# Differential attention in a vision tower: the first softmax's 1/sum moved behind the value product

## What was changed

The first softmax's rows are left without their 1/sum. The second one's factor is multiplied by sum1 instead (`relate`), so that a slot takes one operation on VectorE, and the output of the value product is multiplied by 1/sum1 in `put`; for that, GpSimd widens 1/sum1 to one column per channel (`widen`), and TensorE turns it in the free third part of the last transposed tile. The tails share rows between heads, so they keep both factors: their first product goes from VectorE to GpSimd (`scale_tails`). The values reach SBUF in three copies rather than five, with the zeros now in the weights. Value products are issued for two strips at a time, alternating between them.

```diff
-PVS = HP + 1
+PVS = HP // 2 + 1
...
@@ GpSimd @@
+            def widen(b):
+                wait_count(pool, s_rel, STEPS - 1, b, STEPS - 1, met=s_const)
+                wait_count(pool, s_te, FLIPS, b - 1, FLIPS, met=s_const)
+                pool.tensor_copy(ix[:, :, :], rcp[:, 0, 0:H].unsqueeze(2).broadcast_to([128, H, HD])).then_inc(s_ix, 1)
+
+            def scale_tails(b, j):
+                wait_count(pool, s_fac, STEPS, b, j + 1, met=s_const)
+                for s, t in enumerate(slots_of(j)):
+                    if t >= H:
+                        pool.tensor_scalar(prob[:, j, 1, s, :], prob[:, j, 1, s, :], rcp[:, 1, t:t + 1], 1.0,
+                                           ALU.mult, ALU.mult).then_inc(s_sc, 1)
+
             def body(b, i, u):
-                if not (isinstance(b, int) and b + 2 >= B):
+                more = not (isinstance(b, int) and b + 2 >= B)
+                scale_tails(b, 2)
+                widen(b)
+                if more:
                     fetch(b + 2, u)
                     spread(b + 2, u)
+                scale_tails(b, 3)
+                if more:
                     wrap(b + 2, u)
...
@@ TensorE @@
                 pe.matmul(bx[:, 0:D], xc[u][:, 0:KA], w[:, 4, :], start=True, stop=True)
-                pe.matmul(bx[0:KBP, D:2 * D], xc[u][:, KA:], w[:, 4, :], start=True, stop=True)
-                pe.matmul(bx[KBP:, D:2 * D], xc[u][:, KA:], w[:, 4, :], start=True, stop=True).then_inc(s_v, 1)
+                pe.matmul(bx[0:KBP, D:2 * D + 2 * HD], xc[u][:, KA:], wv[:, 0, :], start=True, stop=True)
+                pe.matmul(bx[KBP:, D:2 * D], xc[u][:, KA:], wv[:, 1, 0:D], start=True, stop=True).then_inc(s_v, 1)
...
+                    if k == FLIPS - 1:
+                        wait_count(pe, s_ix, 1, b, 1)
+                        ins = pe.matmul(bt[k % 2][:, 2 * 128:3 * 128], ix[:, :, :].rearrange("p h d -> p (h d)"),
+                                        ident[0][:, :], start=True, stop=True)
...
-                    out = bo[32 * g:32 * g + 32, 0:KA]
+                    pair = [(k, bo[32 * k:32 * k + 32, 0:KA]) for k in (g, g + 1)]
                     for o in range(2):
-                        pe.matmul(out, va[u][:, g, o, :], flip[:, g, 2 * o, :], start=o == 0, stop=False)
-                    ins = pe.matmul(out, vb[u][:, g, :], flip[:, g, 1, :], start=False, stop=True)
+                        for k, out in pair:
+                            pe.matmul(out, va_of(u, k, o), flip[:, k, 2 * o, :], start=o == 0, stop=False)
+                    for k, out in pair:
+                        ins = pe.matmul(out, vb[u][:, k, :], flip[:, k, 1, :], start=False, stop=True)
...
                     turn(b - 1, 3)
-                    weigh(b - 1, 1 - u, 3)
+                    weigh(b - 1, 1 - u, 2)
...
                 turn(b, 1)
-                weigh(b, u, 0)
...
                 turn(b, 2)
-                weigh(b, u, 1)
-                weigh(b, u, 2)
+                weigh(b, u, 0)
...
@@ ScalarE, evict @@
-                    n = 3 * 128 if 2 * k + 1 < SLOTS else 2 * 128
-                    act.activation(flip[:, k, :, :].rearrange("p c q -> p (c q)")[:, 0:n], bt[k % 2][:, 0:n], ACT.Copy)\
+                    act.activation(flip[:, k, :, :].rearrange("p c q -> p (c q)"), bt[k % 2][:, 0:3 * 128], ACT.Copy)\
...
@@ VectorE @@
+            def relate(b, j):
+                lo, hi = UNIT * j, min(UNIT * (j + 1), H)
+                if lo < hi:
+                    wait_count(dve, s_fac, STEPS, b, j + 1)
+                    dve.tensor_tensor(rcp[:, 1, lo:hi], rcp[:, 1, lo:hi], rsum[:, 0, lo:hi], ALU.mult).then_inc(s_rel, 1)
...
             def combine(b, j):
-                wait_count(dve, s_fac, STEPS, b, j + 1)
-                for s, t in enumerate(slots_of(j)):
-                    dve.tensor_scalar(prob[:, j, 1, s, :], prob[:, j, 1, s, :], rcp[:, 1, t:t + 1], None, ALU.mult)\
-                        .then_inc(s_sc, 1)
+                if j < STEPS - 1:
+                    wait_count(dve, s_rel, STEPS - 1, b, j + 1)
                 wait_count(dve, s_t, FLIPS, b - 1, slots_of(j)[-1] // 2 + 1)
                 for s, t in enumerate(slots_of(j)):
                     at = ODD * (t % 2)
-                    wait_count(dve, s_sc, SLOTS, b, t + 1)
-                    ins = dve.scalar_tensor_tensor(out=att[:, t // 2, at:at + NT], in0=prob[:, j, 0, s, :],
-                                                   scalar=rcp[:, 0, t:t + 1], in1=prob[:, j, 1, s, :],
+                    plain, scaled, factor = prob[:, j, 0, s, :], prob[:, j, 1, s, :], rcp[:, 1, t:t + 1]
+                    if t >= H:
+                        wait_count(dve, s_sc, len(TAILS), b, t - H + 1)
+                        plain, scaled, factor = scaled, plain, rcp[:, 0, t:t + 1]
+                    ins = dve.scalar_tensor_tensor(out=att[:, t // 2, at:at + NT], in0=scaled, scalar=factor, in1=plain,
                                                    op0=ALU.mult, op1=ALU.add)
...
             def put(b):
                 wait_count(dve, s_pv, PVS, b, PVS)
-                dve.tensor_copy(xt[:, ds(b * NT, NT)], bo[:, 0:NT]).then_inc(s_o, 1)
+                wait_count(dve, s_te, FLIPS, b, FLIPS)
+                dve.tensor_tensor(xt[:, ds(b * NT, KA)], bo[:, 0:KA], flip[:, FLIPS - 1, 2, :], ALU.mult)
+                dve.tensor_copy(xt[:, ds(b * NT + KA, KB)], bo[:, KA:NT]).then_inc(s_o, 1)
```

More of the change, by code:

```diff
@@ L583, in attention_phase @@
         flip = sb("flip", [128, FLIPS, 3, 128])
-        va = [sb(f"va{u}", [128, HP, 2, 2 * HD]) for u in range(2)]
+        wv = sb("wv", [128, 2, D + 2 * HD])
+        va = [sb(f"va{u}", [128, HP, 2, 3 * HD]) for u in range(2)]
         vb = [sb(f"vb{u}", [128, HP, 2 * HD]) for u in range(2)]
         vc = [sb(f"vc{u}", [128, 96]) for u in range(2)]
+        ix = sb("ix", [128, H, HD])
         bx = ps("bx", [128, 512])
@@ L593, in attention_phase @@
         s_zero = sem("zero")
+        s_wv = sem("wv")
         s_lam = sem("lam")
@@ L605, in attention_phase @@
         s_fac = sem("fac")
+        s_rel = sem("rel")
+        s_ix = sem("ix")
         s_sc = sem("sc")
@@ L623, in _ @@
             for u in range(2):
-                for t in (xc[u][:, NT:], qm[u][:, :, H:, :], va[u][:, :, :, :], vb[u][:, :, :], vc[u][:, :]):
+                for t in (xc[u][:, NT:], qm[u][:, :, H:, :], va[u][:, :, :, :], vc[u][:, :]):
                     pool.memset(t, 0.0)
+            pool.memset(wv[:, :, :], 0.0)
             ins = pool.memset(att[:, :, :], 0.0)
@@ L629, in _ @@
             pool.wait_ge(s_const, CONST)
+            pairs = w[:, 4, :].rearrange("p (g o d) -> p g o d", g=HP, o=2)
+            for o in range(2):
+                pool.tensor_copy(wv[:, o, 0:D].rearrange("p (g o d) -> p g o d", g=HP, o=2)[:, :, o, :], pairs[:, :, o, :])
+            pool.tensor_copy(wv[:, 0, D:], w[:, 4, D - 2 * HD:]).then_inc(s_wv, 1)
             def fetch(b, u):
@@ L669, in _ @@
             pe.wait_ge(s_zero, 1)
+            pe.wait_ge(s_wv, 1)
             def queries(b, u):
@@ L713, in turn, with va_of @@
                         ins = pe.transpose(bt[k % 2][:, c * 128:(c + 1) * 128], att[:, k, col:col + 128], ident[0][:, :])
+                    if k == FLIPS - 1:
+                        wait_count(pe, s_ix, 1, b, 1)
+                        ins = pe.matmul(bt[k % 2][:, 2 * 128:3 * 128], ix[:, :, :].rearrange("p h d -> p (h d)"),
+                                        ident[0][:, :], start=True, stop=True)
                     ins.then_inc(s_t, 1)
+            def va_of(u, g, o):
+                return va[u][:, g, :, :].rearrange("p o d -> p (o d)")[:, 32 * o:32 * o + 32]
             def weigh(b, u, g):
-                wait_count(pe, s_te, FLIPS, b, g + 1 if g < HP else FLIPS)
+                wait_count(pe, s_te, FLIPS, b, g + 2 if g < HP else FLIPS)
                 if g == 0:
@@ L732, in weigh @@
                             at = KB * TAILS[i].index(2 * g + o)
-                            pe.matmul(out, va[u][:, g, o, :], flip[:, HP + i // 2, 2 * (i % 2), at:at + KB],
+                            pe.matmul(out, va_of(u, g, o), flip[:, HP + i // 2, 2 * (i % 2), at:at + KB],
                                       start=o == 0, stop=False)
@@ L783, in _ @@
             turn(B - 1, 3)
-            weigh(B - 1, 1, 3)
+            weigh(B - 1, 1, 2)
             weigh(B - 1, 1, HP)
@@ L809, in values @@
                 wait_count(act, s_pv, PVS, b - 2, PVS)
[L810 to L816, removed]
+                act.activation(va[u][:, :, :, 0:HD], bx[:, 0:D].rearrange("p (g o d) -> p g o d", g=HP, o=2), ACT.Copy)
+                act.activation(vb[u][:, :, :].rearrange("p g c -> p (g c)"), bx[:, D:2 * D], ACT.Copy)
+                act.activation(vc[u][0:KBP, :].rearrange("p (o c) -> p o c", o=2)[:, :, 0:HD],
+                               bx[0:KBP, 2 * D:2 * D + 2 * HD].rearrange("p (o d) -> p o d", o=2),
+                               ACT.Copy).then_inc(s_ve, 1)
```

(8 more changed lines are left out.)

## The computation

```python
q1, k1, q2, k2, v = (heads(...) for ...)      # 8 heads of 16 channels, 169 tokens
a1 = softmax(q1 @ k1.T / 4)                   # b, h, 169, 169
a2 = softmax(q2 @ k2.T / 4)
attn = a1 - lam * a2                          # lam: one number per head
o = attn @ v
```

## Baseline

| What | Value |
|---|---|
| timed runs, median | 1931.53 us |
| span of the profiled execution, first to last instruction | 1924.0 us |
| TensorE busy, of the span | 1444.6 us (75%) |
| VectorE busy | 1485.6 us (77%) |
| ScalarE busy | 1175.2 us (61%) |
| GpSimd busy | 1000.8 us (52%) |
| 560 to 840 us (attention): TensorE busy | 280.00 of 280 us |
| the same: VectorE, ScalarE, GpSimd | 277.91, 243.79, 123.10 us |
| the same: granted TensorE clock, as a share | 1.00 |

### Profiler output for the unedited kernel

How to read it: one execution, slowest core, us unless ns; L and a number is a source line. 1 busy time by engine, 2 the same in 40 slices (tenths; PEclk the granted TensorE clock), 3 DMA queues, 4 the chain that set the end, 5 groups by cost and what they waited for, 6 DMA issues and landing times. The chain is left out here.

```text
span 1924.0 us, 46187 instructions
## 1 busy us (share of the span) xinstructions
PE 1444.6 (75%) x11607; PEld 1285.8 (67%) x11607; DVE 1485.6 (77%) x4944; ACT 1175.2 (61%) x4747; POOL 1000.8 (52%) x1208
## 2 busy tenths in 40 slices
PE   4786669999999999999999998434332139999600
PEld 3776658888888888888888887323332128888500
DVE  4998929999999999999999998766675613333267
ACT  3567548888888888888888887211221027766400
POOL 2444344454443443544434432187878747777553
PEclk7988869999999999999999999555555569999855
DMA  4110000000000000000000000211111213333276
GB/s 143 59 44 17 1 8 2 1 0 0 0 0 0 0 0 0 0 0 0 0 0 0 0 0 5 91 35 38 37 36 36 59 44 102 101 93 97 67 178 163
DMA packets 70147, 70.11 MB, mean 36 GB/s; under 512 B 12597, under 2 KB 60810, under 8 KB 69952
## 3 DMA queue, kind: packets, MB, share of 16 engines
q1 hardware_dynamic: 46616, 41.57, 7.8%
q0 software_dynamic: 12544, 22.29, 3.9%
q10 hardware_dynamic: 10920, 5.54, 1.1%
HBM read 40.43 MB, written 29.88 MB: 37 GB/s over the span
## 5 line engine op out<-in xcount | busy, mean ns | idle before, releaser
L824 ACT ACTIVATE a_prob<-a_bs,a_nmax 128x169 f32<-128x169 f32 x1408 | 546.4, 419 | 115.3 <-DVE a_nmax L881 113.7
L639 POOL TENSOR_TENSOR a_qm<-a_qf,a_hmask 128x1024 f32<-128x1024 f32 x128 | 248.5, 1942 | 492.8 <-ACT a_qf L796 492.8
L700 PE MATMUL a_bs<-a_kf,a_qm 128*128 128x169 f32 x2816 | 473.0, 316 | 0.6 <-ACT a_prob L824 0.6
L700 PEld LDWEIGHTS a_bs<-a_kf,a_qm 128*128 128x128 f32 x2816 | 407.6, 189 | 40.5 <-issue 36.5
L906 DVE SCALAR_TENSOR_TENSOR a_att<-a_prob,a_rcp 128x169 f32<-128x169 f32 x704 | 341.7, 538 | 0.0
L881 DVE TENSOR_REDUCE a_nmax<-a_bs 128x3 f32<-128x507 f32 (+1 forms) x512 | 315.9, 617 | 11.9 <-PE a_bs L700 11.8
L824 ACT ACTIVATION_READ_ACCUMULATOR a_prob<-a_bs,a_nmax 128x1 f32 x1408 | 314.7, 224 | 0.0
L1092 POOL DMA_INDIRECT routed_rows<-r_rows,r_slot x208 | 220.7, 1061 | 72.7 <-issue 71.5
L1507 DVE COPY e_wc<-k_weights 128x512 f32 x184 | 80.8, 439 | 199.9 <-PE e_yp L1457 118.7
L1524 POOL DMA_INDIRECT expert_rows<-e_ys,e_xin x184 | 182.8, 993 | 67.3 <-issue 44.5
L899 DVE TENSOR_SCALAR a_prob<-a_prob,a_rcp 128x169 f32<-128x169 f32 x704 | 189.6, 322 | 6.8
(11 more groups left out here) (184 smaller groups left out, 2664.2 us busy)
## 6 DMA issues: line engine op xcount, KB each, us to landing
e_xin<-routed_rows SPq DMA_DIRECT2D x184, 64.5 KB, 1.8
c_yin<-expert_rows SPq DMA_DIRECT2D x8, 1352.0 KB
t_raw_p<-in_x_dram SPq DMA_DIRECT2D x16, 338.0 KB
out_dram<-c_res ACTq DMA_DIRECT2D x8, 676.0 KB
t_raw_d<-in_x_dram SPq DMA_DIRECT2D x16, 312.0 KB
k_weights<-in_w_dram SPq DMA_DIRECT2D x1, 4096.0 KB, 13.4
routed_rows<-r_rows,r_slot POOLq DMA_INDIRECT x208, 2.4
expert_rows<-e_ys,e_xin POOLq DMA_INDIRECT x184, 2.2
```

Source lines behind the costliest of these rows:

```text
L639: pool.tensor_tensor(qm[u][:, a, 0:H, :], qf[u][:, a, 0:KA].unsqueeze(1).broadcast_to([128, H, KA]), hmask[:, :].unsqueeze(2).broadcast_to ...
L700: ins = pe.matmul(bs[n % 4][:, s * NT:(s + 1) * NT], qm[u][:, a, t, :], kf[u][:, a, k0:k0 + NT], start=True, stop=True)
L824: ins = act.activation(prob[:, j, a, s, :], bs[n % 4][:, s * NT:(s + 1) * NT], ACT.Exp, bias=nmax[:, a, t:t + 1], accum_out=rsum[:, a, t:t ...
```

## On the chip

Change in run time: +8.1%.

The changed kernel takes 2084.82 us, the median of four runs (2079.5 to 2094.83), against 1930.06 us for the kernel before: 1.0809 times as long, with an interval of 1.0785 to 1.0833. The profiled execution took 2094.83 us, the longest of the four, and its span is 2092.7 us, 168.7 us more than the span before.

A forecast was written before the change was run, and what follows sets the result against it. A chain of waits over ScalarE, GpSimd and VectorE bounds the kernel: 8.63 less 0.15, plus 5.90, 0.35 twice, 0.1, 0.33 and 0.63 give 16.1 us, 1.85 more. Over 62 images, about 115 us: 2050 us, range 2015 to 2085.

The forecast's parts named there:

- a ring over three engines: Attention stage: a chain of waits through ScalarE, GpSimd and VectorE closes the 14.28 us period, growing to 16.1 us.
- the first term of that sum: From ScalarE's exponentials to GpSimd's start on the query columns: 8.63 us less an estimated 0.15, ScalarE working without a gap.
- The other terms: GpSimd's query columns 5.90 us, two late products 0.35 each, signalling 0.1, VectorE's last combine 0.33, then 0.63 to exponentials.
- TensorE's saving: On TensorE, one wide-narrow tile change fewer and overlapping paired strips: some 0.4 us an image, becoming only idle time.

## Review

### Why the direction was right and the size too small

The main cause of the slowdown is the place of two small products. The change moves the products of the last group's two tail slots from VectorE to GpSimd, behind the 5.7 us in which GpSimd makes the query columns of a later image. VectorE's last combine of an image needs them, the next maxima stand behind that combine, ScalarE's exponentials need the maxima, and the query copy that starts GpSimd's 5.7 us stands behind those exponentials. Moving nothing but these two products in the kernel before took it from 1926.67 to 2047.73 us; making them ahead of the query columns in the changed kernel gave 1927.53 us; making them on VectorE gave 1875.26 us. This chain, from one image's exponentials to the next image's, is the ring of what follows.

- The prediction took VectorE to be stretched by a ring over three engines and not to set the period. Right: the profile before had it busy for 277.91 of 280 us, yet all eleven products per image left it, and even with the late ones made early on GpSimd the kernel took 1927.53 us, as long as before. Part of that busy time was standing still for GpSimd. TensorE was busy for all of the 280 us before, so it too stood close to setting the period; but the terms of the ring read from that profile gave 16.25 us for the kernel with only the late products moved, and it measured 16.19, so the ring held hardly any slack.
- It had the ring grow from 14.28 to 16.1 us an image, 115 us in all, to 2050 us. Right in kind, too small: the undisturbed period is 16.6 us, the mean of the stage 16.89, and the kernel took 1.0809 times as long. Scaled to the 1931.53 us of the kernel before, that is about 2088 us.
- The step that failed is the first term of that sum: 8.63 us, less 0.15, from ScalarE's exponentials to the query columns, on the ground that ScalarE works there without a gap. It measured 8.94, so the term was 0.46 us an image too small, some 28 us in all. A gap appeared that the rows before don't have: ScalarE waits 0.59 to 0.71 us for the query product, since the load of its tokens on GpSimd now stands behind a tail product and the widened factor, and these wait for VectorE. Without the gap of 0.59 the term would be 8.35. Loading the tokens first took the undisturbed period from 16.62 to 15.84 us and the kernel to 2061.24 us. The other terms held: 5.70 us for the query columns (5.90 forecast), 0.79 for the products (0.70), 0.48 for signalling and combine (0.43), 0.63 to the next exponentials (0.63).
- Left out of the sum were the clock and the start. With the longer ring TensorE stands idle for about 1.9 us in an image, and the granted clock, 1.00 before, falls to half 21 times in the stage, 17 times for some 3 us and 4 times for some 7; the mean of the stage is 0.95. The mean period without its first distance is 16.80 us and the undisturbed one 16.62, so these periods are worth some 0.2 us an image, an estimate of 11 us in all. The first distance, 22.55 us against 14.73 before, adds another 6; with the tokens loaded first it was 14.61.
- It put TensorE's saving at 0.4 us an image and had it become idle time. Right for this kernel, and too small as a price. With the late products back on VectorE the period is 13.1 to 13.4 us, about 1.0 us less than before, and the kernel 2.6% faster; TensorE waits for no other engine there and ScalarE waits for it, so that TensorE most likely sets this period, though no run tests it. The loads of weights show where from, first in the kernel before (two strips together, then one alone), then in the changed one (two alternated):

```profile
601.38 0.39 PEld L725 LDWEIGHTS a_bo<-a_flip,a_va 128*32 128x32 f32 x6 [0.17 <-issue]
...
601.98 0.22 PEld L726 LDWEIGHTS a_bo<-a_flip,a_vb 128*32 128x32 f32 x2
602.40 1.73 PEld L700 LDWEIGHTS a_bs<-a_kf,a_qm 128*128 128x128 f32 x12 [0.20 <-issue]
...
604.87 0.36 PEld L725 LDWEIGHTS a_bo<-a_flip,a_va 128*32 128x32 f32 x4 [0.17 <-issue]
605.22 0.22 PEld L726 LDWEIGHTS a_bo<-a_flip,a_vb 128*32 128x32 f32 x2
```

```profile
604.15 0.36 PEld L764 LDWEIGHTS a_bo<-a_flip,a_va 128*32 128x32 f32 x8 [0.17 <-issue]
...
604.51 0.23 PEld L766 LDWEIGHTS a_bo<-a_flip,a_vb 128*32 128x32 f32 x4
```

Twelve records of two alternated strips take 0.59 us, as long as six of one strip (0.57); before, the twelve of two strips one behind the other took 0.82. With two strips alone and two together before, two pairs now, and the gaps of 0.17 to 0.20 us at each change of width, that is about 1.1 us less; turning the widened factor takes some of it back. The Trainium skill, "TensorE: Matmul & The Clock Gate", section "Part 3: Packing small matmuls — row/col tiling", says that small products at different places of the array can run at the same time; the records of the loads agree, 0.59 against 0.57 us.

### What to carry to other kernels

When work moves from a full engine to an idle one, ask where in that engine's queue it stands and who waits for it, not how long it takes: 0.8 us of products behind 5.7 us of other work lengthened each image by 1.9 us when moved alone. A full engine need not set the pace; follow one period back over all engines until it closes, and see whether its busy time holds standstill. A new operation with a semaphore wait delays everything queued behind it too, here the token load behind the widened factor.

### What the runs showed of the hardware

- Some operations of VectorE stand still while GpSimd makes its large two-operand product. In the changed kernel a factor of two columns lasted 1.81 us, to within 0.01 us of the end of GpSimd's 1.90 (618.37 + 1.81 against 618.27 + 1.90), where three columns take 0.15 undisturbed; in the kernel before a pair of combines lasted 2.40 us, and 0.76 after the change. A product with a number per row stood still too: with the late products back on VectorE two of them lasted 2.20 us beside the large product. The row maxima, which read PSUM, ran beside it in their usual 0.67 us. Beside GpSimd's smaller products two took 0.75 us, where three take 0.74 undisturbed (both in the kernel before). The Trainium skill, "SBUF — State Buffer", section "SBUF: two separate sides", calls this an exclusive lock that the first comer holds for its whole instruction, on VectorE's side for operations with two SBUF inputs or in a two-port performance mode. The factor and the combine have two such inputs, and the traces agree for them; no run shows in which mode the product with a number per row ran.
- The granted clock fell from 1.00 to 0.50, the lower of its two levels, after an idle stretch of TensorE of 1.8 to 1.9 us, in 21 places of the changed kernel's attention stage and not in the other images with the same stretch. In the kernel before with only the late products moved, where the wait is 1.1 us, it stayed at 1.00 from 560 to 1120 us.
